# Four gated layers on eight cores: third layer's rotary sum read from PSUM, floor by tensor_reduce, new slot orders on four engines, weights loaded a layer ahead, contiguous keys in the fourth layer

**Profile.** How to read it: one execution, slowest core, us unless ns; L and a number is a source line. 1 busy time by engine, 2 the same in 40 slices (tenths; PEclk the granted TensorE clock), 3 DMA queues, 4 the chain that set the end, 5 groups by cost and what they waited for, 6 DMA issues and landing times. The chain is left out here.

```text
span 1084.1 us, 22531 instructions; the slowest of 8 cores (1075.3 to 1084.1 us)
## 1 busy us (share of the span) xinstructions
PE 936.1 (86%) x8061; PEld 649.7 (60%) x8061; DVE 754.2 (70%) x1584; ACT 693.9 (64%) x1928; POOL 361.9 (33%) x344
## 2 busy tenths in 40 slices
PE   4899998599998667999999999999999999756885
PEld 3556666246766235776666666667666666644553
DVE  5555553434665777888898898988889888523565
ACT  2665665147786464887768877778777687422564
POOL 3412232102342225534444454454444444200000
PEclk9999999688999788999999999999999999866898
DMA  7000000500000544423442452353245222033000
GB/s 209 26 1 2 1 1 2 166 1 1 2 1 4 143 127 110 128 56 73 107 130 53 113 130 62 61 163 74 69 95 146 45 58 72 1 92 114 1 1 6
DMA packets 36358, 71.70 MB, mean 66 GB/s; under 512 B 10880, under 2 KB 16280, under 8 KB 36248
## 3 DMA queue, kind: packets, MB, share of 16 engines
q1 hardware_dynamic: 36248, 70.26, 25.1%
HBM read 51.11 MB, written 1.05 MB: 48 GB/s over the span
## 5 line engine op out<-in xcount | busy, mean ns | idle before, releaser
L2484 ACT ACTIVATE l2f_p<-ps,l2f_negmax 128x96 f32<-128x96 f32 x384 | 125.6, 340 | 48.8 <-DVE l2f_negmax L2223 48.0
L1910 PE MATMUL ps<-l2f_wqkv,l2f_xsT 128*128 128x512 f32 x288 | 143.4, 621 | 1.6 <-ACT l2f_xsT L2431 1.0
L64 ACT ACT_TABLE_LOAD x109 | 139.8, 1283 | 6.5 <-PEq L37 3.9
L280 POOL TENSOR_TENSOR l_p<-l_p,l_rinv 128x256 f32<-128x256 f32 (+18 forms) x64 | 74.7, 1168 | 200.1 <-DVE l_rinv L274 200.1
L1752 POOL TENSOR_TENSOR l2f_cosd<-l2f_cosd,l2f_rn 128x1024 f32<-128x1024 f32 x48 | 91.3, 1901 | 138.4 <-DVE l2f_cosd L2216 138.4
L1796 POOL TENSOR_TENSOR l2f_p<-l2f_p,l2f_rinv 128x384 f32<-128x384 f32 x96 | 82.4, 858 | 69.1 <-DVE l2f_rinv L2231 69.1
L1947 PE MATMUL ps<-l2f_kT,l2f_qT 64*64 64x96 f32 x1536 | 86.2, 253 | 0.0
L1947 PEld LDWEIGHTS ps<-l2f_kT,l2f_qT 64*64 64x64 f32 x1536 | 67.8, 135 | 23.7 <-issue 23.7
L2484 ACT ACTIVATION_READ_ACCUMULATOR l2f_p<-ps,l2f_negmax 128x1 f32 x384 | 78.3, 204 | 0.0
L1910 PEld LDWEIGHTS ps<-l2f_wqkv,l2f_xsT 128*128 128x128 f32 x288 | 49.9, 193 | 43.8 <-issue 36.8
L1982 PEld LDWEIGHTS ps<-l2f_pT,l2f_vw 96*64 96x64 f32 x1536 | 53.2, 138 | 33.8 <-issue 24.7
(11 more groups left out here) (280 smaller groups left out, 2102.0 us busy)
## 6 DMA issues: line engine op xcount, KB each, us to landing
mamba_rows<-mamba_low_rank SPq DMA_DIRECT2D x64, 256.0 KB, 5.1
l2f_wqkv<-L_ffn_Wqkv_dram SPq DMA_DIRECT2D x18, 512.0 KB, 7.8
l2f_vw<-l2f_vt SPq DMA_DIRECT2D x24, 384.0 KB, 4.2
l_w<-L_w_dram SPq DMA_DIRECT2D x10, 768.0 KB, 10.8
l2f_vw<-l2f_vt SPq DMA_DIRECT2D x24, 256.0 KB, 3.6
l2f_wo<-L_ffn_Wo_dram SPq DMA_DIRECT2D x6, 512.0 KB
l2f_vw<-l2f_vt SPq DMA_DIRECT2D x18, 128.0 KB, 2.3
l2f_w<-L_ffn_W_dram SPq DMA_DIRECT2D x6, 344.0 KB
```

The source lines that it names most:

```text
L64: self.nc.scalar.preload_act_table_set(name)
L280: self.nc.gpsimd.tensor_tensor(self.p[:, n % self.bufs, :, 0:nk], self.p[:, n % self.bufs, :, 0:nk], self.rinv[:, n].unsqueeze(2).broadcas ...
L1910: ins = nc.tensor.matmul(g.ps[:, 2 * (k % 2) + hf], xsT[:, WINDOW + t * P:WINDOW + (t + 1) * P], wqkv[:, d % SLOTS, k * HD + hf * 512:k * ...
L2484: ins = nc.scalar.activation(p[:, i % 2, c], g.ps[:, 4, c * KW:(c + 1) * KW], ACT.Exp, bias=negmax[:, s, col:col + 1], accum_out=rowsum[:, ...
```

**Old kernel.**

| | us |
|---|---|
| median of 3 runs (1086.97 to 1156.23) | 1087.27 |
| the profiled execution, slowest core's time | 1085.86 |
| its span, first to last instruction, core 3 | 1084.1 |
| spans of the eight cores | 1075.3 to 1084.1 |
| PE busy (share of the span) | 936.1 (86%) |
| DVE busy | 754.2 (70%) |
| ACT busy | 693.9 (64%) |
| POOL busy | 361.9 (33%) |

**Reference program.**

```python
def _layernorm(x, axis=-1, eps=1e-05):
    m = jnp.mean(x, axis=axis, keepdims=True)
    v = jnp.var(x, axis=axis, keepdims=True)
    return (x - m) / jnp.sqrt(v + eps)

# for layer k in 0..3:
xn = _layernorm(x, axis=-1)
s = _Lk_attn_ref(xn, ...)
g = _silu(_Lk_ffn_ref(xn, ...))
x = x + s * g
```

```python
def l2norm(t):
    return t / jnp.maximum(jnp.linalg.norm(t, axis=-1, keepdims=True), 1e-12)

def attn_layer(x, Wqkv, qs, ksc, Wo):
    ...
    q = l2norm(q) * qs
    k = l2norm(k) * ksc
    ...
    q = q * cos * scale + rotate_half(q) * sin * scale
    k = k * cos * inv + rotate_half(k) * sin * inv
    out = local_attention(q, k, v)          # windows of 32, a window sees itself and the one before
    ...
    return out @ Wo

for i in range(DEPTH):                      # DEPTH = 6
    x = attn_layer(shift_tokens(x), Wqkv[i], q_scale[i], k_scale[i], Wo[i]) + x
    x = ffn_layer(shift_tokens(x), ln_g[i], ln_b[i], W1[i], b1[i], W2[i], b2[i]) + x
```

**Change tried.**

- **Third layer, rotary.** `sines` comes first and has a tile per k; `cosines` then writes its product in place in PSUM and waits for `read_out`; `rotate` adds PSUM and swp into cosd, and now holds the wait for `qk_turned`. The values' product on PE, project(m,2), waits for `summed[0]` in place of `read_out[0]`.
- **Third layer, floor.** The sum of squares goes into one half of a pair tile whose other half holds 1e-24, and a `tensor_reduce` with max over the pairs takes the place of the `tensor_scalar`.
- **Third layer, orders.** All four lists are new: parts of the attention of a tile stand a slot later (scores 1 to 3, first turn, mix, shift), the mamba prologue's steps stand in earlier slots, POOL's scaled_rotary and one scan_sum a slot later. `m_sum_started` is split in two semaphores.
- **Stage starts.** In layers 0 and 2 the deviation of the second normalization is computed from the same moments, as var (1 + eps) + eps^2, in the same power on POOL with twice the columns; the second normalized tile is written straight from x. The third layer makes no xnT. In layer 1 POOL no longer clears the probabilities.
- **Weights.** The second layer's weights but its experts load at the end of the first layer's SP list, the third layer's first weights (6.4 MB) behind the second layer's experts. In the first layer the loads have other orders and separate semaphores, Wout comes after the experts.
- **Fourth layer.** Keys are stored in 8 DMAs (4 on SP's queue, 4 on ACT's) in an order that makes the load one contiguous DMA; only the first group of experts is loaded ahead of it.

```diff
-        nc.vector.tensor_scalar(self.mv[:, :, 1], self.mv[:, :, 1], LN_EPS, None, ALU.add).then_inc(self.var_ready, 1)
+        nc.vector.tensor_scalar(self.var[:, 0], self.mv[:, :, 1], LN_EPS, None, ALU.add).then_inc(self.var_ready, 1)
+        if self.twice:
+            nc.vector.tensor_scalar(self.var[:, 1], self.mv[:, :, 1], 1.0 + LN_EPS, LN_EPS * LN_EPS,
+                                    ALU.mult, ALU.add).then_inc(self.var_ready, 1)
...
+    def vector_again(self, dve, out, semaphore):
+
+        for n in range(NT):
+            self.nc.vector.tensor_scalar(out[:, n], self.g.x[:, n], self.mv[:, n, 0:1], self.rstd[:, 1, n:n + 1],
+                                         ALU.subtract, ALU.mult).then_inc(semaphore, 1)
...
-        pool.wait_ge(self.var_ready, 1)
-        self.nc.gpsimd.tensor_tensor(self.rstd[:], self.mv[:, :, 1], self.g.neghalf[:, 0:NT],
+        k = 2 if self.twice else 1
+        pool.wait_ge(self.var_ready, k)
+        self.nc.gpsimd.tensor_tensor(self.rstd[:, 0:k].rearrange("p k n -> p (k n)"),
+                                     self.var[:, 0:k].rearrange("p k n -> p (k n)"), self.g.neghalf[:, 0:k * NT],
                                      ALU.pow).then_inc(self.rstd_ready, 1)
...
-            nc.gpsimd.memset(at.p[:], 0.0).then_inc(at.p_zeroed, 1)
...
-            loads(sp)
+            mix.load_experts(sp, "L1")
+            g.third.loads(sp)
...
-                    pe.wait_ge(read_out[0], m + 1)
+                    pe.wait_ge(summed[0], m + 1)
...
 
             def slot(m):
+                scores(m - 1, 1)
+                mix(m - 2)
+                turn(m - 1, 0)
+                scores(m - 1, 2)
+                shift(m - 2)
                 project(m, 2)
-                m_project(m + 1, 1)
-                m_low_rank(m, 1)
                 o_product(m - 2)
-                m_steps(m, 1)
+                pv(m - 1, 0)
                 turn_xn2(m - 2)
-                pv(m - 1, 0)
+                scores(m - 1, 3)
                 gates(m - 2)
-                scores(m - 1, 3)
                 turn(m - 1, 1)
+                m_project(m + 2, 1)
                 turn_qk(m, 0)
+                m_turn(m + 6)
                 halves(m - 2)
                 pv(m - 1, 1)
+                m_project(m + 3, 0)
                 turn(m - 1, 2)
+                m_steps(m, 1)
+                feed(m - 2)
                 turn_qk(m, 1)
-                feed(m - 2)
                 turn_y(m + 1)
                 turn(m - 1, 3)
+                project(m + 1, 0)
                 scores(m, 0)
-                project(m + 1, 0)
+                pv(m - 1, 2)
                 m_low_rank(m + 1, 0)
-                pv(m - 1, 2)
-                scores(m, 1)
+                project(m + 1, 1)
                 pv(m - 1, 3)
-                m_turn(m + 2)
-                project(m + 1, 1)
-                mix(m - 1)
-                scores(m, 2)
-                shift(m - 1)
-                m_project(m + 2, 0)
-                turn(m, 0)
                 m_steps(m + 1, 0)
+                m_low_rank(m + 1, 1)
 
...
-                ch.done(nc.vector.tensor_reduce(ss[:, k], heads(sq[:, k]), AX_X, ALU.add))
+                ch.done(nc.vector.tensor_reduce(sums[:, k, :, 0], heads(sq[:, k]), AX_X, ALU.add))
                 ch.join()
-                nc.vector.tensor_scalar(ss[:, k], ss[:, k], 1e-24, None, ALU.max).then_inc(ss_ready[k], 1)
+                nc.vector.tensor_reduce(ss[:, k], sums[:, k], AX_X, ALU.max).then_inc(ss_ready[k], 1)
 
             def cosines(m, k):
                 if not real(m):
                     return
                 d, t = m // TILES, m % TILES
                 dve.wait_ge(rot_ready, 6 * (d + 1))
+                dve.wait_ge(sq_ready[k], m + 1)
+                dve.wait_ge(read_out[k], m + 1)
+                nc.vector.tensor_tensor(
+                    heads(banks(2 * k, 2)), heads(banks(2 * k, 2)),
+                    rot[:, d % 2, k, 0, t].unsqueeze(1).broadcast_to([P, HEADS, DH]), ALU.mult).then_inc(cos_ready[k], 1)
+
+            def sines(m, k):
+                if not real(m):
+                    return
+                d, t = m // TILES, m % TILES
+                dve.wait_ge(rot_ready, 6 * (d + 1))
+                dve.wait_ge(sq_ready[k], m + 1)
+                if m > 0:
+                    dve.wait_ge(summed[k], m)
+                for to, frm in SW:
+                    ins = nc.vector.tensor_tensor(
+                        heads(swp[k])[:, :, to:to + 32], heads(banks(2 * k, 2))[:, :, frm:frm + 32],
+                        rot[:, d % 2, k, 1, t, to:to + 32].unsqueeze(1).broadcast_to([P, HEADS, 32]), ALU.mult)
+                ins.then_inc(read_out[k], 1)
+
+            def rotate(m, k):
+                if not real(m):
+                    return
+                dve.wait_ge(cos_ready[k], m + 1)
                 if m > 0:
                     dve.wait_ge(qk_turned[k], m)
-                dve.wait_ge(sq_ready[k], m + 1)
-                ch.done(nc.vector.tensor_tensor(
-                    heads(cosd[:, k]), heads(banks(2 * k, 2)),
-                    rot[:, d % 2, k, 0, t].unsqueeze(1).broadcast_to([P, HEADS, DH]), ALU.mult))
-
-            def sines(m, k):
-                if not real(m):
-                    return
-                d, t = m // TILES, m % TILES
-                if m + k > 0:
-                    dve.wait_ge(summed[1 - k], m + k)
-                for to, frm in SW:
-                    ins = nc.vector.tensor_tensor(
-                        heads(swp[:])[:, :, to:to + 32], heads(banks(2 * k, 2))[:, :, frm:frm + 32],
-                        rot[:, d % 2, k, 1, t, to:to + 32].unsqueeze(1).broadcast_to([P, HEADS, 32]), ALU.mult)
-                ins.then_inc(read_out[k], 1)
-
-            def rotate(m, k):
-                if not real(m):
-                    return
-                ch.join()
-                dve.wait_ge(read_out[k], m + 1)
-                nc.vector.tensor_tensor(cosd[:, k], cosd[:, k], swp[:], ALU.add).then_inc(summed[k], 1)
+                nc.vector.tensor_tensor(cosd[:, k], banks(2 * k, 2), swp[k], ALU.add).then_inc(summed[k], 1)
...
             def slot(m):
-                m_moments_of(m + 3)
+                m_negate(m)
+                bands(m + 4)
                 normalize_shifted(m - 3)
+                sines(m - 1, 1)
+                o_residual(m - 3)
                 inverse_sums(m - 2, 1)
-                o_residual(m - 3)
+                m_low_copy(m - 1, 1)
                 cosines(m - 1, 1)
                 inverse_sums(m - 2, 2)
-                m_convolve(m, 0)
-                sines(m - 1, 1)
-                m_convolve(m, 1)
                 rotate(m - 1, 1)
+                copy_probs(m - 2, 1)
                 maxima(m - 2, 3)
-                copy_probs(m - 2, 1)
-                m_step_sizes(m - 1, 0)
                 gate_hidden(m - 3)
-                bands(m - 1)
-                scan_in(m - 2, 0)
-                m_negate(m - 1)
+                scan_in(m - 2, 1)
                 inverse_sums(m - 2, 3)
+                feed_out(m - 3)
                 copy_probs(m - 2, 2)
-                feed_out(m - 3)
-                scan_in(m - 2, 1)
+                m_convolve(m + 6, 1)
                 scan(m - 2, 0)
                 scan(m - 2, 1)
-                maxima(m - 1, 0)
+                m_step_sizes(m - 1, 0)
+                copy_probs(m - 2, 3)
                 m_step_sizes(m - 1, 1)
                 scan_out(m - 2, 0)
                 scan_out(m - 2, 1)
+                scan_in(m - 1, 0)
+                maxima(m - 1, 0)
+                m_low_copy(m, 0)
+                sines(m, 0)
+                pads(m + 7)
+                norms(m, 0)
                 inverse_sums(m - 1, 0)
-                copy_probs(m - 2, 3)
-                m_normalize(m + 1)
-                m_low_copy(m, 0)
                 cosines(m, 0)
                 maxima(m - 1, 1)
-                sines(m, 0)
-                o_gate(m - 2)
-                norms(m, 0)
                 rotate(m, 0)
                 mix_out(m - 2)
                 norms(m, 1)
+                o_gate(m - 2)
+                maxima(m - 1, 2)
                 moments_of(m - 2)
-                maxima(m - 1, 2)
-                pads(m + 1)
-                m_low_copy(m, 1)
                 copy_probs(m - 1, 0)
+                m_convolve(m + 7, 0)
...
             def slot(m):
-                copy_outputs(m - 3, 1)
-                decay(m - 2, 0)
-                exps(m - 2, 0)
-                m_gate(m - 1, 1)
-                squares(m - 1, 0)
-                copy_outputs(m - 3, 2)
-                copy_outputs(m - 3, 3)
-                m_inner(m - 1, 1)
-                m_copy_dt(m - 1, 0)
-                decay(m - 2, 1)
                 exps(m - 2, 1)
-                m_affine(m + 2)
-                m_copy_x(m, 0)
-                squares(m - 1, 1)
+                inverse_norms(m - 1, 0)
+                exps(m - 2, 2)
```

(71 more changed lines are left out.)

404 lines of the change are left out of this document (217 added, 187 removed).

**After the run.** Change in run time: -3.0%.

The changed kernel takes 1055.33 us (median of 9 runs, lowest 1052.28) against 1087.76 in the same series (median of 10). The ratio is 0.9697, 95% interval 0.9681 to 0.9712: 3.0% faster, 32.4 us between the medians. The forecast was 1060, with a range of 1044 to 1074.

The account below looks back on a forecast made before the run. PE was taken to bound the kernel, with DVE close behind. Terms -1.3 - 6.0 - 6.5 - 11.2 - .6 - 1.4 = -27.0 took the profiled 1085.86 us to 1058.9; with 1.4 for the median, 1060, range 1044 to 1074.

Parts of the forecast that it names:

- In a slot with two scans DVE sets the time. [...] I take 22.65: Third layer's steady slots: the 7 with two scans are set by DVE and go from 23.48 to 22.65 us.
- the three waits that I counted there: PE in steady one-scan slots: .07 before scores, .35 before gates, .27 before the next queries' product; sum .69 us.
- The reason with the floor: Steady two-scan slots: two floors as tensor_reduce instead of tensor_scalar give DVE back .48 us a slot.
- The memset's mechanism: Second layer's start: POOL's memset beside DVE's xn made it 4.08 us instead of 1.11; removing it gives -3.0.
- The loads' 2.3: Second layer's start: PE's wait of 2.28 us for the load of l_wo goes with early loading, -2.3.
- The .7 for the clock: Second layer's start: .7 us gained by an earlier rise of the clock, within the term of -6.0.
- rival (c): Third layer's start: POOL's tables and DVE's normalized tiles block one another for all 3.2 us, total 1063; chance .08.
- I let two of them fall towards 22.6: Third layer's start: two mamba prologue slots of 26.1 and 24.4 us fall towards 22.6, giving 3.5 + 1.8.
- the first near 420: Sign in the changed profile: the third layer's first output product (L1992 before) starts near 420 us (417.5 to 422.5).
- (a): Steady slots: the order closes every gap, slot 21.65 us, total 1046; chance .20.
- (b): Steady slots: waits only change place and nothing is gained, mean slot 22.9, total 1071.5 us; chance .22.
- (d): Steady slots: POOL's scale of quad 3 is blocked beside DVE's scans, 43.8 us slower, total 1103; chance .05.

Follow-up runs that it names:

- experiment 4: Changed kernel with both DVE edits undone (floor by tensor_scalar, cosine product in SBUF), new orders kept: mean slot 21.963 us, ratio 0.9749.
- experiment 9: Changed kernel with POOL's memset of 128x4096 back in the second layer, weights early: second layer 152.5 us on cores 0 to 3, 4.3 longer.
- Experiments 8 to 10: Changed kernel with second and third layers' weights loaded at their own layer's start, with the memset back, and with both: second layer 156.3, 152.5, 155.7 us.
- norms_early: Changed kernel with ACT's affine step right behind copy_values and the keys' inverse norms ahead of copy_values: median 1048.32 us, ratio 0.9641, mean slot 21.699.
- affine_first: Changed kernel with ACT's affine step moved right behind copy_values: mean slot 21.955 us, median of four runs 1059.30, lowest 1051.0.

**Why the prediction was right, and where its steps missed.**

**The sum** was -27.0 and the medians of the stages give -33.6. The direction, the range and most places were right. The two terms of the third layer were mis-sized in opposite directions (8.2 too little in the steady slots, 3.8 too much at the start), so part of how close the sum came is luck, and one reason was wrong.

**Steady slots, -19.4 against -11.2.** The 21.51 of PE's own work was right (21.52). The step that failed is "In a slot with two scans DVE sets the time. [...] I take 22.65". Those slots take 21.80 to 22.03, 21.97 in the mean, as the others do. Already before they lasted 23.31 and not 23.48; the tenth slot, with one scan, was as long, and the mean hid it. Their extra .72 was no lack of DVE time. PE waited there .47 for exponentials (L1941) and .12 for ACT's output copy (L1982), and experiment 4 runs the same DVE steps as before in slots of 21.96. This one term is 7 x .68 = 4.8 us. The other 3.4 are the 14 slots with one scan, forecast at 22.20 and measured at 21.96. Of the three waits that I counted there, the one of the gates came (.24 instead of .35), the one of the next queries' product came smaller (.11 instead of .27), the one of .07 did not come, and one of .08 that I had not counted did: .44 instead of .69.

**The reason with the floor** fell. I counted .48 us for it in each of the 7 two-scan slots. In the new order it is worth .00 (21.964 against 21.958), in the old .46 in the mean of all slots. What blocks a DVE instruction beside POOL is where the order puts them, and either repair takes the blocking away; the other .41 comes by the order alone. The Trainium skill ("SBUF — State Buffer", Who interferes with whom) has tensor_reduce never contend; the 185 to 188 ns of all 45 floors agree, and so do the 174 to 816 of the tensor_scalar.

**First and second layer: right in direction and near in size.** -2.1 and -6.7. The memset's mechanism was right by experiment 9 (4.08 us again): PE's wait for xn fell from 10.20 to 7.04 on every core. The loads' 2.3 were read on core 3; over the cores of before that wait is .2 to 3.0, 1.7 in the median. The .7 for the clock was too little: PE's work took 139.2 us at a granted clock of .90 before and 136.6 at .93 after. These terms are what the two removals give together. Experiments 8 to 10 show 4.3 and 8.1 apart and 7.5 together.

**Third layer's start: -2.7 against -6.5.** The first query product came 1.8 earlier, 2.1 forecast. DVE lost 1.3 us to contention, of which .4 reaches PE on most cores, where I took .7; rival (c), that all 3.2 us block, was wrong. What failed is "I let two of them fall towards 22.6": 54.7 us to the first mix instead of 55.6. Even these .9 are not clear of the spread, since the same stretch takes 56.3 to 57.3 in norms_early. The windows of it on core 1, before and after, then on core 3:

```profile
368.05:423.61 55.56, 40.99 (x261) 22.45 (x262) 43.32 (x61) 31.25 (x86) 23.48 (x19) 0.85 0.38 107
```

```profile
358.77:413.53 54.76, 40.80 (x261) 21.42 (x261) 42.99 (x62) 31.45 (x83) 18.43 (x13) 0.84 0.35 83
```

```profile
369.89:426.22 56.33, 41.59 (x260) 22.59 (x261) 43.41 (x62) 31.24 (x86) 23.61 (x19) 0.85 0.43 113
```

```profile
359.33:413.88 54.55, 44.11 (x261) 22.61 (x261) 41.93 (x62) 31.57 (x83) 18.48 (x13) 0.78 0.36 84
```

The waits hardly fell: window less PE's busy time is 14.6 and then 14.0 us on core 1, and 14.5 and 13.8 in the median of the cores. Core 3 was granted a lower clock there, .78 instead of .85. Its same instructions took 2.5 us longer and its waits were 4.3 us shorter, and it came out no later than the others. So the clock did not take the gain back; the gain did not come. Which steps hold PE in these slots in the new order was not tested, but the longest wait, that of the earlier trace rows, is still there:

```profile
406.40 0.64 PE L2015 MATMUL ps<-ident,l2f_p 128*96 128x128 f32 x4 [3.30 <-POOL l2f_p L1856]
```

The sign "the first near 420" left out the 7.3 us forecast for the first two layers. With them the sum says 412.4, and the first mix started at 413.88.

**The end, -2.7 against -2.0.** The two parts of it differ from the forecast in opposite ways: -5.0 to the fourth layer's x, +2.3 in it. The medians of PE's busy time and of the rest of each stretch tell them apart. To x, PE's work took 43.6 us at a granted clock of .85 before and 39.9 at .93 after, and the rest fell from 14.3 to 12.9. In the fourth layer the work took 83.3 at .84 and then 86.5 at .80, and the rest fell from 33.3 to 32.2. So the waits gave some 2.4 us, near the 2.0 forecast, and the clock gave 3.7 in one part and took 3.3 in the next. Why it was granted so is open, and the fourth layer took 113.3 to 119.9 by core in the changed kernel and in norms_early alike.

**Rivals.** (a) is what norms_early shows to be there: 21.70 against the bound of 21.65. The changed kernel stopped one longer wait short of it. (b) was wrong in the changed kernel, and right in affine_first, where one wait only changed its place. (d): POOL's scale was not blocked in the steady slots (823 to 828 ns); PE stood only .08 us a slot behind it there. Once before them it was blocked as before: PE waits 3.30 for it on all eight cores, 3.28 to 3.36 in the kernel before.

**What to carry to other kernels.**

Where an engine is at 94% and the next at 89%, an order written by hand can be worth more than a cheaper instruction, and the two can be the same gain twice: undo each with and without the other before adding them up. A wait named in a trace is the last link of a chain on its engine's list; moving one step moves the wait, as in affine_first, until all that stands ahead of the late result has moved. A load that waits and a slow operation ahead of it hide one another in the same way. Before a change is explained by one core's rows, split the stretch on every core into the engine's work and its waits: here the core that was shown had a lower clock than the others, and it told another story. Count the waits from the busy time too, as a list of the longer ones leaves out the short ones.
